# Context load and split ahead of the FFN weight sums, the second q load behind the probability transposes, and one softmax reciprocal for two units

### What is the reference?

```python
x = x + xattn(layernorm(x), ctx)      # B=4, S=512, D=512, 16 heads of 128, fp32
#   q = rms_norm(x @ q_w + q_b) * nq_s; keys 0..256 "image" (ki_w, vi_w), keys 257..511 "text" (k_w, v_w)
#   out = softmax(q k_img^T / sqrt(128)) v_img + softmax(q k_txt^T / sqrt(128)) v_txt;  out @ o_w + o_b
x = x + ffn(layernorm(x), w1, w2, w3) # hidden 1408
#   bitlinear(x, w) = act_quant(x) @ weight_quant(w).T     int8 rows, ternary weights by mean(|w|)
#   ffn(x) = bitlinear(silu(bitlinear(x, w1)) * bitlinear(x, w3), w2)
```

### What does the change do?

In the head of batches 1 to 3 SyncE loads the second q chunk and the context ahead of the x transposes, and the context's maximum, its reduction, its scale and its split stand earlier in the order of VectorE, GpSimd and ScalarE; the sum and the rounding of the FFN weight stand one tile later. The load of the second q chunk leaves `core`, where it stood between the transposes of units 60 and 61. In `core`, units 0 to 59 are inverted and made into probabilities one slot later (lag 3 and 5), units 60 to 63 as before (2 and 4), and one reciprocal and one scaling of the inverses serve the two units of a pair among the first 60.

```diff
+        SINGLE = NU - 4
+        def units_at(s, lag):
+            return [u for u in range(NU) if u + lag + (u < SINGLE) == s]
+        def inversion(n):
+            b, u = n // NU, n % NU
+            return b * (SINGLE // 2 + NU - SINGLE) + (u // 2 if u < SINGLE else SINGLE // 2 + u - SINGLE)
+        def inverted(u):
+            return 0 if u < SINGLE and u % 2 else 2 if u < SINGLE else 1
...
             def head(b):                                # SyncE
-                turn_x_halves(b)
+                sp.wait_ge(s_op, 16 * b - 8)
+                load_half(WQ, 1, 0)
+                load_half(WQ, 1, 1)
                 sp.wait_ge(s_pv, H * b)
                 load_context_raw(b)
+                turn_x_halves(b)
...
                     if u == 44:
                         sp.wait_ge(s_op, 16 * b + 4)
-                    if u == 60:
-                        sp.wait_ge(s_op, 16 * b + 8)
-                    for u0, c in ((44, 0), (60, 1)):
-                        if u0 <= u < u0 + 2:
-                            load_half(WQ, c, u - u0)
+                    if 44 <= u < 46:
+                        load_half(WQ, 0, u - 44)
...
                     qk_high(b, 0, j)                    # GpSimd, head
-                    if j == 2:
+                    if j == (1 if b else 2):
                         context_max(b)
-                    if j == 5 and b:
+                    if j == 7 and b:
                         pool.wait_ge(s_fsum, b)
...
-                    u = s - LAG_REC                     # GpSimd, core
-                    if 0 <= u < NU:
-                        n = NU * b + u
-                        pool.wait_ge(s_rec, n + 1)
-                        pool.tensor_scalar(srp[:, n % 8, :], srec[:, n % 8, :], SP_, 0.0, ALU.mult, ALU.add)
+                    for u in units_at(s, LAG_REC):
+                        n, k = NU * b + u, inverted(u)
+                        if k:
+                            pool.wait_ge(s_rec, inversion(n) + 1)
+                            pool.tensor_scalar(srp[:, n % 8:n % 8 + k, :], srec[:, n % 8:n % 8 + k, :], SP_, 0.0,
+                                               ALU.mult, ALU.add).then_inc(s_srp, 1)
...
                     q_tile(b, j)                        # ScalarE, head
-                    if b and j == 5:
+                    if b and j == 6:
                         act.activation(f_tern, f_raw, ACT.Abs, accum_out=mx[:, b - 1:b]).then_inc(s_fsum, 1)
-                    if b and j == 9:
+                    if b and j == 10:
                         act.activation(f_raw, f_raw, ACT.Identity, scale=isc[:, b - 1:b], bias=magic[:, 0:1])
-                    if j == (6 if b else 10):
+                    if j == (3 if b else 10):
                         context_high(b)
...
-                    u = s - LAG_REC                     # ScalarE, core
+                    for u in units_at(s, LAG_REC):
-                        act.wait_ge(s_srp, n + 1)
+                        act.wait_ge(s_srp, inversion(n) + 1)
...
                     qk_low(b, 0, j)                     # VectorE, head
-                    if j == 2:
+                    if j == (0 if b else 2):
                         context_max(b)
-                    if j == 4:
+                    if j == (2 if b else 4):
                         context_scale(b)
-                    if b and j == 7:
+                    if b and j == 9:
                         ternary_scale(b)
-                    if j == (7 if b else 11):
+                    if j == (4 if b else 11):
                         context_low(b)
-                    if b and j == 13:
+                    if b and j == 14:
                         ternary(b)
...
-                    u = s - LAG_REC                     # VectorE, core
-                    if 0 <= u < NU:
-                        dve.wait_ge(s_exp, n + 1)
-                        dve.reciprocal(srec[:, n % 8, :], ssum[:, n % 8, :]).then_inc(s_rec, 1)
-                    u = s - LAG_LOW
-                    if 0 <= u < NU:
+                    for u in units_at(s, LAG_REC):
+                        n, k = NU * b + u, inverted(u)
+                        if k:
+                            dve.wait_ge(s_exp, n + k)
+                            dve.reciprocal(srec[:, n % 8:n % 8 + k, :], ssum[:, n % 8:n % 8 + k, :])
+                    for u in units_at(s, LAG_LOW):
```

More of the change, by code:

```diff
@@ L882, in core @@
                             .then_inc(s_rdy, 1)
-                    u = s - LAG_REC
-                    if 0 <= u < NU:
-                        n = NU * b + u
-                        pool.wait_ge(s_rec, n + 1)
-                        pool.tensor_scalar(srp[:, n % 8, :], srec[:, n % 8, :], SP_, 0.0, ALU.mult, ALU.add)\
-                            .then_inc(s_srp, 1)
+                    for u in units_at(s, LAG_REC):
[4 more added lines that the diff above has]
+                                               ALU.mult, ALU.add).then_inc(s_srp, 1)
                         if n >= RING:
@@ L1626, in core @@
                         ins.then_inc(s_raw, 1)
-                    u = s - LAG_REC
-                    if 0 <= u < NU:
-                        n = NU * b + u
-                        dve.wait_ge(s_exp, n + 1)
-                        dve.reciprocal(srec[:, n % 8, :], ssum[:, n % 8, :]).then_inc(s_rec, 1)
-                    u = s - LAG_LOW
-                    if 0 <= u < NU:
+                    for u in units_at(s, LAG_REC):
+                        n, k = NU * b + u, inverted(u)
+                        if k:
+                            dve.wait_ge(s_exp, n + k)
+                            dve.reciprocal(srec[:, n % 8:n % 8 + k, :], ssum[:, n % 8:n % 8 + k, :])\
+                               .then_inc(s_rec, 1)
+                    for u in units_at(s, LAG_LOW):
                         n = NU * b + u
```

### What did one profiled run look like?

How to read it: one execution, slowest core, us unless ns; L and a number is a source line. 1 busy time by engine, 2 the same in 40 slices (tenths; PEclk the granted TensorE clock), 3 DMA queues, 4 the chain that set the end, 5 groups by cost and what they waited for, 6 DMA issues and landing times.

```text
span 1283.1 us, 21041 instructions
## 1 busy us (share of the span) xinstructions
PE 1179.1 (92%) x6156; PEld 604.7 (47%) x6167; DVE 1079.9 (84%) x3019; ACT 898.9 (70%) x2024; POOL 452.2 (35%) x959
## 2 busy tenths in 40 slices
PE   4976279999999999999999999998999999999998
PEld 2455234444345844443448544443477444434443
DVE  6898578999759789999579699996697999967885
ACT  6999847877338767876387588771775888745774
POOL 0332104555214335554034255550231455542230
PEclk8988689999999999999999999999999999999999
DMA  9859577998595959998867599977767799794443
GB/s 351 307 196 374 217 292 152 189 216 163 107 287 165 287 174 235 186 202 156 219 220 249 198 201 190 213 155 171 248 180 256 201 194 195 159 262 140 111 109 97
DMA packets 404819, 263.80 MB, mean 206 GB/s; under 512 B 348225, under 2 KB 365249, under 8 KB 393442
## 3 DMA queue, kind: packets, MB, share of 16 engines
q1 hardware_dynamic: 404440, 262.39, 77.5%
q10 hardware_dynamic: 266, 0.08, 0.0%
HBM read 138.91 MB, written 36.86 MB: 137 GB/s over the span
## 4 chain that ended last, share of the span: by engine, by line
PE 39%; DVE 13%; issue 11%; ACT 5%; POOL 3%; DMA 1%; SPq 1%; DVEq 0%; ACTq 0%
PE psum L1791 10%; PE psum L1793 10%; PE psum L1792 10%; PE psum L2011 5%; DVE ring L1638 5%; ACT ring L1114 4%; PE psum L2021 3%; POOL snmax L881 2%; DVE ring L1622 2%; DMA pt<-ring 1%; DVE xres L1590 1%; DVE acc_q L1432 1%; DVE smax L1622 1%; SPq L764 1%; DVE ring L1279 0%
## 5 line engine op out<-in xcount | busy, mean ns | idle before, releaser
L1114 ACT ACTIVATE ring<-ring,snmax 128x257 f32<-128x257 f32 (+1 forms) x512 | 254.6, 499 | 122.0 <-POOL snmax L881 122.0
L1791 PE MATMUL psum<-xc,ws 128*128 128x255 f16 (+2 forms) x768 | 240.9, 314 | 30.6 <-ACT ring L1007 11.9
L1792 PE MATMUL psum<-xc,ws 128*128 128x255 f16 (+2 forms) x768 | 240.7, 313 | 0.0
L1793 PE MATMUL psum<-xc,ws 128*128 128x255 f16 (+2 forms) x768 | 240.6, 313 | 0.0
L1622 DVE CUSTOM_DVE_ANT_0 ring<-psum,rob,rq 128x257 f32<-128x257 f32 (+1 forms) x512 | 225.3, 479 | 2.6 <-PE psum L1793 2.6
L1638 DVE SCALAR_TENSOR_TENSOR ring<-ring,srp 128x257 f16<-128x257 f32 (+1 forms) x512 | 223.3, 481 | 0.3 <-ACT ring L1123 0.3
L881 POOL TENSOR_SCALAR snmax<-smax 128x2 f32<-128x2 f32 x256 | 85.3, 333 | 277.8 <-DVE smax L1622 277.8
L891 POOL TENSOR_SCALAR ring<-ring,srec 128x255 f16<-128x255 f32 x256 | 141.0, 551 | 25.3 <-DMA pt<-ring 1.2
L1123 ACT ACTIVATE ring<-ring,srp 128x257 f16<-128x257 f32 x256 | 127.7, 499 | 1.5 <-POOL srp L887 1.4
L1791 PEld LDWEIGHTS psum<-xc,ws 128*128 128x128 f16 x768 | 76.6, 100 | 72.5 <-issue 32.6
L1791 PE MATMUL psum<-pt,vt 128*128 128x512 f16 x256 | 97.6, 381 | 13.4 <-DMA pt<-ring 12.7
(11 more groups left out here) (256 smaller groups left out, 2437.6 us busy)
## 6 DMA issues: line engine op xcount, KB each, us to landing
ws<-w_split SPq DMA_DIRECT2D x50, 1024.0 KB, 6.8
ws<-w_split SPq DMA_DIRECT2D x60, 512.0 KB, 5.3
w_split<-ws SPq DMA_DIRECT2D x16, 1024.0 KB, 5.3
w_split<-pt SPq DMA_DIRECT2D x8, 1024.0 KB, 7.6
vt<-in_L_ffn_w_dram SPq DMA_DIRECT2D x8, 704.0 KB, 9.6
ffn_t<-vt SPq DMA_DIRECT2D x3, 1408.0 KB, 10.5
qt<-in_L_xattn_q_w_dram SPq DMA_DIRECT2D x8, 512.0 KB, 9.7
vt<-in_ctx_dram SPq DMA_DIRECT2D x4, 1024.0 KB, 6.0
```

Of the source, the lines that this page charges most:

```text
L1114: e = act.activation(exps(n)[:, c0:c1], exps(n)[:, c0:c1], ACT.Exp, bias=snmax[:, n % 8, k:k + 1], accum_out=ssum[:, n % 8, k:k + 1])
L1791: pe.matmul(dst, lh, rh, start=first, stop=False)
L1792: pe.matmul(dst, lh, rl, start=False, stop=False)
L1793: return pe.matmul(dst, ll, rh, start=False, stop=last)
```

### How fast was the old version?

| | |
|---|---|
| median of 3 runs | 1282.86 us (1282.04 to 1283.64) |
| profiled execution, its own time | 1284.85 us |
| its span, first to last instruction | 1283.1 us |
| mean granted TensorE clock | 0.975 |
| TensorE (PE) busy | 1179.1 us, 92% |
| VectorE (DVE) busy | 1079.9 us, 84% |
| ScalarE (ACT) busy | 898.9 us, 70% |
| GpSimd (POOL) busy | 452.2 us, 35% |
| chain that ended last | PE 39%, DVE 13%, issue 11%, ACT 5%, POOL 3% |

### What was predicted before the run?

TensorE and VectorE were taken to bound the 64 softmax units, VectorE from about the seventeenth; savings of 16 + 2 + 3 - 6 = 15 us gave 1268 us, between 1260 and 1279.

### Did it help?

The edit cost 0.78% of the run time.

The changed kernel takes 1292.97 us (median of 5 runs, 1290.99 to 1296.23) against 1282.86 us for the kernel before: ratio 1.0078, 95% interval 1.0057 to 1.0099. It is slower by 10 us. The profiled execution took 1295.15 us, with a span of 1293.4 us; VectorE's busy time fell from 1079.9 to 1063.5 us and GpSimd's from 452.2 to 433.6 us, and the time did not follow.

The account below looks back on a forecast made before the run.

Parts of the forecast that it names:

- ... splitting ahead of the sum shifts these waits rather than ending them: 2 us won.: Batch starts: of TensorE's 5.8 us of waits for ScalarE's squares, splitting the context before the FFN sum wins 2 us.
- Over 4 x 110 us that makes 440 x 0.036 = 16 us.: From about the seventeenth unit of each batch VectorE sets the pace; TensorE can give back 3.6 us in 100: 16 us.
- ... so the change halves that: 3.9 us in 100.: VectorE-paced units: reciprocals cost 7.8 us in 100, a pair no more than a single one, so 3.9 in 100 saved.
- ... their transposes come some 2 us closer ... I take 6 us off.: All but four units are scaled one slot later, so TensorE's 7 waits become more and longer: 6 us lost.
- ... of the 12.7 us of waits for transposed probabilities perhaps 3 go: Last units' transposes no longer queue behind the second q load: perhaps 3 of 12.7 us of waits go.
- The strongest way to the other side: Later transposes stop TensorE four times per batch for 2 us, x waits lose 8: 24 us more, 1307 us; slower 0.09.

### Why the kernel became slower where it was forecast faster

- **The main cause: the new order of computation in the heads.** The whole change takes 1293.0 us; with only that order put back it takes 1278.3 us, 14.7 us less, and 18.0 of the 19.2 us between the two profiled spans arise in the three heads. ScalarE came to the context split after q tile 3 and stood 4.7 to 6.9 us in each of three heads (16.6 us in all, 3.9 before, none with the old order and the moved loads) for the context's scale, which hangs on GpSimd's reduction over the partitions. With the split two tiles later, still ahead of the FFN sum, the kernel took 1283.2 us, so some 8 to 10 of the 14.7 us hang on where the split asks for the scale. With the split, the sum and the rounding in their old places and only the maximum, its reduction and the scale early, it took 1277.5 us, so another 5 to 7 us lie with the split ahead of the sum and the sum and rounding one tile later. ScalarE stood 6.4 us before the roundings with the split two tiles later, and 1.3 us here. These were not taken apart further. From the kernel before (1282.6 us) the medians run: the softmax part alone 1283.6 us, with the moved loads 1278.3 us, with the new order as well 1293.0 us.
- **"... splitting ahead of the sum shifts these waits rather than ending them: 2 us won."** This step of the forecast, on the new order in the head, failed, in sign. It priced TensorE's waits for ScalarE's squares, 5.8 us before, and never the wait that the new order gives ScalarE itself. They became 11.5 us. The trace before had the price: GpSimd's reduction was ready 5.0 to 7.7 us after VectorE's maximum, and ScalarE, with three tiles and a sum in between, still stood 3.9 us for it in two of the heads. The moved loads, by contrast, are good: the change without the head's compute order took 1278.3 us with the context and the second q chunk loaded early and 1283.6 us with both loads back, and the waits for the squares were 0 and 5.3 us. Which of the two loads wins this was not tested.
- **"Over 4 x 110 us that makes 440 x 0.036 = 16 us."** This term, for the stretches in which VectorE was taken to set the pace, was mis-sized, and it is the largest of the sum. Four units are 36 matmuls 0.216 us apart, 7.77 us. By the starts of its matmuls, TensorE kept that pace in all cores before up to unit 32, waits for transposes apart, and in batch 0 to the end; VectorE needed 8.44 us for four units there, and was falling behind without stopping TensorE yet. Only in the second half of batches 1 and 2 and at the end of batch 3 did VectorE hold TensorE back, to 8.34 us for four units, by 7 to 9 us in all. A VectorE busy 39.69 us of 40 was at its limit, but TensorE, 38.56 of 40, was near its own too. After the change TensorE keeps 7.77 us in those stretches, but stops for transposes instead: units 40 to 44 take 12.0, 13.4 and 10.1 us in batches 1 to 3, against 8.6, 8.4 and 9.7 before. From the first score to the last, the cores take 135.1, 136.4 and 135.2 us, against 134.4, 134.3 and 134.5. So in batches 1 to 3 nothing of the 16 us is left.
- **"... so the change halves that: 3.9 us in 100."** This took the reciprocals' busy time, 7.8 us in 100, for time that VectorE would get back. The 164 ns of a reciprocal's record overlap the next instruction, which starts 0.07 to 0.08 us after the reciprocal does. VectorE's time for four units fell from 8.34 us to 8.14 us, 2.4%, and 0.13 of the 0.20 us came from the later slot, not from the sharing: with one reciprocal for each unit in the later slot it took 8.21 us.
- **"... their transposes come some 2 us closer ... I take 6 us off."** The price for making the probabilities one slot later was right in kind, and near in size. With the softmax part alone the waits for transposed probabilities rose from 12.7 to 19.9 us. Lateness without sharing cost 4 us (1286.6 us against 1282.6), sharing gave 3 back, and the softmax part as a whole changed nothing that can be measured (1283.6 us, ratio 1.0011, 0.9990 to 1.0031).
- **"... of the 12.7 us of waits for transposed probabilities perhaps 3 go"**, with the second q load moved. They went, 2.6 us at the end of batch 1, but TensorE then waited 2.9 us for the low half of the last o, behind VectorE's layernorm of the next x. The wait changed its name: for o 9.0 us in all, 4.7 before.
- **No price for the clock.** The forecast had none. The trace after has 8 stretches of 3.4 us at the 1.2 GHz level between 200 and 1200 us, the trace before 4, each worth about 1.7 us. The stops that brought them were only 2.4 to 4.1 us from start to start. Not every such stop brings one: a gap of 2.98 us in the trace before did not. The clock follows the stops and is the smaller part of the loss by the order: with the head's order back there are still 5 such stretches, in a kernel 14.7 us faster.
- **The strongest way to the other side**, which the forecast put at 1307 us, named late transposes and late x. The transposes were there with a smaller sum, and the x transposes, issued at the same time as before (352.5 us against 352.8 in batch 1), cost nothing there. The head's compute order was not among the rivals.

What stays open: whether the softmax part gains anything beside the moved loads; the loads alone were not run. Beside the loads and the new order it does not: without the softmax part that kernel took 1289.2 us, with it 1293.0 us.

### What carries over to other kernels?

Before moving an operation ahead on an in-order engine, look up what it waits for and how long that takes from its first cause to its last: here a record of 0.38 us stood at the end of nearly 7 us between the maximum and its reduction, most of it hidden until then by three tiles and a sum on ScalarE. Moving the loads was worth 5 us; moving the consumer with them cost 15. And count what a saving frees only where the next engine's own pace, here 7.77 us for four units, leaves room for it.

### What did the runs show of the hardware?

- Stops of TensorE of 2.4 to 2.5 us between two starts, after long full stretches, were followed several times by 3.4 us at the 1.2 GHz level (406.71 us after the change); others as long were not (2.43 us at 923.5 and 2.50 us at 944.9). So a short stop costs up to 1.7 us more than itself.
- A VectorE instruction of two or four columns has a record of 0.16 to 0.18 us, but delays the next independent one by 0.07 to 0.08 us. The Trainium skill, "VectorE: DVE Perf Modes", section "The DRAIN you can't avoid", has the next operation wait until the pipe is empty, except where it is not held. The trace shows the exception here: 554.88 us is before the reciprocal's end at 554.97.
- GpSimd's first reduction of one column over 128 partitions in a head was ready 6.9 us after VectorE's maximum in batch 1 after the change, and 2.7 to 11.2 us over the heads of all eight traces, though its record is 0.38 us long. The second one of a head, for the FFN sum, was ready as early as 0.5 us after ScalarE's sum (386.85 against 386.36 us before the change). So the time lies in front of the first record; what fills it is not shown.
